# A graph network on one core: which engine's progress lets the next gather go, and how many pairs ahead it may run

## The chip, the cores and the metric

The kernel runs on one core of a Trainium2 chip. The metric is the device time of one execution in microseconds (us), lower is better. Engines are named as in the profile: PE (TensorE matmul; PEld its weight loads), DVE (VectorE), ACT (ScalarE), POOL (GpSimd), SP (SyncE). A line such as L1960 is a line of the kernel before.

## What is computed

3125 nodes with 256 features and 53125 edges, sorted by their destination. Four blocks follow each other, each on the layer-normed x and added to x: a graph attention layer with 8 heads, a mixture of 8 experts, a graph convolution of 5 layers, a second mixture. The change touches the first and the third. Cut to what matters:

```python
# attention: a score for each edge and head
alpha = einsum(h[src], a_src) + einsum(h[dst], a_dst) + sum(relu(edge_attr_3 @ edge_W.T + edge_b) * h[dst])
# ... leaky relu, softmax over the edges of a node, weighted sum of h[src]

# graph convolution, five times
xl  = h @ W[l] + b[l]
ee  = edge_attr_128 @ We[l] + be[l]
msg = norm * relu(xl[row] + ee)
agg = zeros_like(xl).at[col].add(msg)
conv = agg + relu(xl + root[l]) / deg[:, None]
h = relu(batch_norm(conv)) + h      # no relu in the last layer
```

## The kernel before, in words

Edges are padded to 416 tiles of 128 edges. A body of a loop takes 16 tiles, that is 8 pairs, in two halves of 4 pairs; 26 bodies make one pass over all edges. Every engine has its own written-out program of one pass, and engines meet at semaphores only; each engine takes its instructions in order. Pair n is pair u of body it, n = 8 it + u.

**Edge stage of a graph layer** (`graph_layer_edges`, five times). For pair n:

- POOL gathers the rows xl[row] of both tiles with two indirect DMAs (L1960) into two of the 16 places of `g.g`.
- PE makes the edge products (L1992, `product`), two pairs ahead of the adds.
- DVE adds gathered rows and products into `g.msg` (L2080, semaphore `raw`), makes the mask of the even tile (L2085, `hot`), and adds the sums of pair n-2 from PSUM into `k.agg` (L2093, `added`).
- ACT makes the mask of the odd tile (L2046, L2049, `act_hot`) and applies the ReLU to `g.msg` in place (L2064, `relu`).
- PE multiplies messages by masks, which sums them by destination (L2005, `summed`, two for each pair).
- SP loads the indices and edge features of a half for the next body once the half's rows have landed and its products are made.

DVE's order in one turn is: the message add of n, one add of sums of pair n-2, the mask, the second add of sums of pair n-2. PE's order is: products of n+2, sums of n, and in the second turn of a body the root tile (L2014).

What paces POOL is a wait ahead of each pair's gathers. `summed` starts at 16, so this one waits until the sums of pair n-4 are made:

```python
pool.wait_ge(g.summed, it * BODY + 2 * (u - WINDOW + 1) + BODY)
```

**Score stage** (`edge_scores`, once). POOL gathers rows of the table of h (L512) into `sc_g`, PE encodes the edge features (L533, `encoded`) and expands the destination's row (L544, `expanded`), ACT applies the ReLU (L587, `relu`), DVE multiplies both (L649, `multiplied`) and reduces by head (L627). The gathered rows are used only when a half is scored (`score_half`, L639 and L641, `scored`) and are kept in memory for a later stage by SP (`kept`). DVE makes the score of half 0 of a body after its sixth product (u = 5), that of half 1 at the body's end. POOL waits, at the start of a half, for the half's indices, for the scores and for the kept rows of the same half one body before, and ahead of each pair for the expansion of pair n-2.

The stage between (`attention_sums`) has the same matmuls with masks (L950), with POOL multiplying (L869) and no gathers.

Of the kernel before, what the change touches and what calls it, by code (L numbers as in the profile page):

```python
# [29 lines left out]
BODY = 16  # L30
# [9 lines left out]
GROW = HROW + HEADS  # L40
ACC = NP + P
LAG = 4
WINDOW = 4
SCORE_WINDOW = 2
LAYERS = 5
XROW = D + 2
PARTS = 3
# [381 lines left out]
def edge_scores(k):  # L429

    nc, a = k.nc, k.a
    PAIRS = BODY // 2
    EB, HB, RING = 4, 2, 4
    W = HALF * P
    with ExitStack() as c:
# [5 lines left out]
        g = sb("g", [P, BODY, GROW])  # L441
# [11 lines left out]
        consts, begun, encoded, relu, hot, expanded, multiplied, summed, raw, scored = map(sem, (  # L453
            "consts", "begun", "encoded", "relu", "hot", "expanded", "multiplied", "summed", "raw", "scored"))
# [5 lines left out]
        @block.sync  # L460
        def _(sp):
            def store(q, halves, rows):

                sp.wait_ge(scored, halves)
                sp.dma_start(rows, alpha[:, q * HALF:(q + 1) * HALF, :]).then_inc(al_out[q], 16)

            def rows_at(it, q):
                return k.e_rows[bass.ds(it, 1), :, q * HALF:(q + 1) * HALF, :].rearrange("a p t c -> p (a t) c")

            def keep(q, landed, rows):  # L470

                for j in range(q * HALF, (q + 1) * HALF):
                    sp.wait_ge(src_in[j], landed)
                sp.dma_start(rows, g[:, q * HALF:(q + 1) * HALF, :]).then_inc(kept[q], 16)

            with sp.Fori(0, ITERS - 1) as it:
                landed = sp.snap(it * 16 + 16)
                halves = [sp.snap(it * 2 + q + 1) for q in range(2)]
                out = [tile_rows(k.alpha_d, it * BODY + q * HALF, HALF) for q in range(2)]
                for q in range(2):  # L480
                    keep(q, landed, rows_at(it, q))
                    store(q, halves[q], out[q])
            for q in range(2):
                keep(q, ITERS * 16, rows_at(ITERS - 1, q))
            for q in range(2):
                store(q, ET // HALF - 1 + q, tile_rows(k.alpha_d, ET - BODY + q * HALF, HALF))
            for q in range(2):
                sp.wait_ge(al_out[q], ITERS * 16)
            for q in range(2):
                sp.wait_ge(kept[q], ITERS * 16)  # L490

        @block.gpsimd
        def _(pool):
            nc.gpsimd.iota(node[:], [[P, K]], base=0, channel_multiplier=1,
                           allow_small_or_imprecise_dtypes=True).then_inc(consts, 1)

            def gather(it, u, first):

                q = 2 * u // HALF
                if u % (PAIRS // 2) == 0:  # L500
                    pool.wait_ge(numbered, q + 1 if first else it * 2 + q + 1)
                    if not first:

                        pool.wait_ge(scored, it * 2 - 1 + q)
                        pool.wait_ge(kept[q], it * 16)
                if not first:
                    pool.wait_ge(expanded, it * PAIRS + u - SCORE_WINDOW + 1)
                elif u >= SCORE_WINDOW:
                    pool.wait_ge(expanded, u - SCORE_WINDOW + 1)
                pool.sem_inc(begun, 1)  # L510
                for j in (2 * u, 2 * u + 1):
                    nc.gpsimd.indirect_dma_start(  # L512
                        out=g[:, j, :], out_offset=None, in_=k.h_table[:, :],
                        in_offset=bass.IndirectOffsetOnAxis(ap=idx[:, q, j % HALF:j % HALF + 1], axis=0)
                    ).then_inc(src_in[j], 16)

            for u in range(PAIRS):
                gather(0, u, True)
            with pool.Fori(1, ITERS) as it:
                for u in range(PAIRS):  # L520
                    gather(it, u, False)
# [1397 lines left out]
def graph_layer_edges(k, l, tag):  # L1919


    nc, a, g = k.nc, k.a, k.gl
    EB, SB = 2, 8
# [5 lines left out]
    @block.sync  # L1929
    def _(sp):  # L1930
        def places(q, it):
            cols = bass.ds(it * (BODY * P) + q * HALF * P, HALF * P)
            return a["src_halves"][bass.ds(it * 2 + q, 1)].rearrange("a p j -> (a p) j"), a["ea128"][:, cols]

        def load_rows(q, of_idx):
            sp.dma_start(g.idx[:, q, :], of_idx).then_inc(g.idx_in[q], 16)

        def load_features(q, of_ea):
            sp.dma_start(g.ea[:, q, :], of_ea).then_inc(g.ea_in[q], 16)

        for s in g.of_nodes:
            sp.sem_clear(s)
        with sp.Fori(0, ITERS - 1) as it:
            at = [places(q, it + 1) for q in range(2)]
            landed = sp.snap(it * 16 + l * (16 * ITERS) + 16)
            used = [sp.snap(it * (BODY // 2) + HALF // 2 * (q + 1)) for q in range(2)]
            for q in range(2):

                for j in range(q * HALF, q * HALF + HALF):
                    sp.wait_ge(g.src_in[j], landed)  # L1950
                load_rows(q, at[q][0])
                sp.wait_ge(g.product, used[q])
                load_features(q, at[q][1])

    @block.gpsimd
    def _(pool):
        def gather(u):
            for j in (2 * u, 2 * u + 1):
                q = j // HALF
                nc.gpsimd.indirect_dma_start(  # L1960
                    out=g.g[:, j, :], out_offset=None, in_=k.xl_table[:, :],
                    in_offset=bass.IndirectOffsetOnAxis(ap=g.idx[:, q, j % HALF:j % HALF + 1], axis=0)
                ).then_inc(g.src_in[j], 16)

        for u in range(BODY // 2):
            if u % (HALF // 2) == 0:
                pool.wait_ge(g.idx_in[u // (HALF // 2)], l * (16 * ITERS) + 16)
                pool.sem_inc(g.begun, 1)
            if u >= WINDOW:
                pool.wait_ge(g.summed, 2 * (u - WINDOW + 1) + BODY)  # L1970
                pool.sem_inc(g.begun, 1)
            gather(u)
        with pool.Fori(1, ITERS) as it:
            for u in range(BODY // 2):
                if u % (HALF // 2) == 0:
                    pool.wait_ge(g.idx_in[u // (HALF // 2)], it * 16 + l * (16 * ITERS) + 16)

                pool.wait_ge(g.summed, it * BODY + 2 * (u - WINDOW + 1) + BODY)
                pool.sem_inc(g.begun, 1)
                gather(u)  # L1980

# [470 lines left out]
```

## Time and profile before

| | us |
|---|---|
| median of 3 runs | 5612.48 |
| lowest, highest | 5610.26, 5619.96 |
| profiled execution, its own time | 5610.26 |
| span in its profile | 5608.5 |
| score stage (65 to 705 us) | 640 |
| edge stage of one layer | 648 to 652 |

How to read it: the profile is one execution on the chip. The stages follow each other without overlap, so their lengths add up. Busy time of an engine is the sum of its instructions; what matters here is what ends an engine's idle time before an instruction, which the profile infers from the semaphores ("remote" is a release that it could not assign). The ends of matmuls are modelled.

### The profile page before, as it was taken

What the parts mean: (1) busy time and instruction counts of PE and PEld (TensorE: products, weight loads), DVE (VectorE), ACT (ScalarE), POOL (GpSimd) and SP (SyncE); (2) the same over time, 40 slices, a digit from 0 to 9 for tenths busy, and PEclk for the clock granted to TensorE, in tenths of its full rate; (3) what the DMA queues carried; (4) which work ended last, traced back from release to release, by engine and by line L of the source; (5) the groups of instructions that cost most, each with busy time, mean ns of one, the idle gap of its engine ahead of it and who ended that gap; (6) DMA issues with size and microseconds to landing.
All of it is one profiled execution on the core that took longest, in us unless ns stands there. A gap on an engine that the chain in (4) does not pass through costs nothing. (4 is left out here: it accounts for less than half of the span.)

```text
span 5608.5 us, 95770 instructions
## 1 busy us (share of the span) xinstructions
PE 4171.8 (74%) x21956; PEld 3404.2 (61%) x21957; DVE 2992.6 (53%) x7137; ACT 2212.0 (39%) x4764; POOL 2966.1 (53%) x3174
## 2 busy tenths in 40 slices
PE   6888828779996777767777677776777767777588
PEld 4555517668885665656666566565666656566455
DVE  5555576652224555555555555555555555555634
ACT  2111136512223444434444344443444434444211
POOL 3666628624333665646666466664666646666142
PEclk8999959879998999989999898988989989999689
DMA  6676638536654444434444344443444434444332
GB/s 206 209 215 213 208 100 221 149 122 185 182 175 128 126 130 126 126 107 126 130 126 126 106 127 126 130 126 104 128 127 129 126 106 126 125 126 127 101 124 80
DMA packets 429338, 782.78 MB, mean 140 GB/s; under 512 B 212572, under 2 KB 269520, under 8 KB 412007
## 3 DMA queue, kind: packets, MB, share of 16 engines
q0 software_dynamic: 136704, 360.53, 23.2%
q1 hardware_dynamic: 281489, 402.18, 22.6%
q10 hardware_dynamic: 11094, 19.50, 1.2%
q8 instruction: 20, 0.33, 0.0%
q14 instruction: 31, 0.25, 0.0%
HBM read 669.16 MB, written 114.48 MB: 140 GB/s over the span
## 5 line engine op out<-in xcount | busy, mean ns | idle before, releaser
L1960 POOL DMA_INDIRECT g_g<-xl_table,g_idx x2080 | 1980.4, 952 | 1303.6 <-issue 548.9
L1992 PE MATMUL g_b<-g_we,g_ea 128*128 128x256 f32 x4160 | 1248.2, 427 | 582.8 <-DVE g_msg L2080 328.7
L2005 PE MATMUL g_b<-g_onehot,g_msg 128*128 128x128 f32 x8320 | 1259.6, 300 | 297.6 <-DVE agg L2093 134.1
L2005 PEld LDWEIGHTS g_b<-g_onehot,g_msg 128*128 128x128 f32 x8320 | 1169.6, 210 | 509.2 <-DVE agg L2093 340.7
L2080 DVE TENSOR_TENSOR g_msg<-g_g,g_b 128x512 f32<-128x512 f32 x1040 | 712.3, 685 | 1082.5 <-DMA g_g<-xl_table,g_idx 627.0
L1992 PEld LDWEIGHTS g_b<-g_we,g_ea 128*128 128x128 f32 x4160 | 784.2, 210 | 750.8 <-DVE g_msg L2080 380.9
L2093 DVE TENSOR_TENSOR agg<-agg,g_b 128x256 f32 x2080 | 862.9, 415 | 406.5 <-issue 172.7
L2046 ACT ACTIVATE g_away<-iota_row,dst_rel 128x128 f32<-128x128 f32 x1040 | 416.5, 400 | 1311.4 <-DMA g_g<-xl_table,g_idx 1138.9
L2064 ACT ACTIVATE g_msg<-g_msg 128x512 f32<-128x512 f32 x1040 | 646.1, 621 | 267.8 <-DVE g_msg L2080 192.1
L544 PE MATMUL sc_pe_h<-ae_h_rows,sc_onehot 128*128 x1664 | 467.4, 428 | 101.4 <-DVE sc_prod L649 95.2
L512 POOL DMA_INDIRECT sc_g<-h_table,sc_idx x416 | 406.4, 977 | 230.5 <-issue 104.3
L2049 ACT ACTIVATE g_onehot<-g_away,g_g 128x128 f32<-128x128 f32 x1040 | 513.1, 493 | 34.5
L544 PEld LDWEIGHTS sc_pe_h<-ae_h_rows,sc_onehot 128*128 128x128 f32 x1664 | 325.0, 206 | 202.3 <-issue 151.2
L1548 ACT ACTIVATE ex_hid<-ex_hp,ex_b 128x256 f32<-128x256 f32 (+1 forms) x320 | 164.9, 516 | 519.3 <-PE ex_hp L1504 502.6
L2085 DVE TENSOR_SCALAR g_onehot<-iota_row,dst_rel,g_g 128x128 f32<-128x128 f32 x1040 | 363.0, 349 | 7.8 <-issue 7.7
L1517 PE MATMUL ex_yp<-ex_w,ex_hid 128*128 128x256 f32 x1536 | 343.9, 383 | 5.0 <-ACT ex_hid L1548 4.8
L1504 PE MATMUL ex_hp<-ex_xt,ex_w 128*128 128x256 f32 (+1 forms) x1280 | 342.4, 426 | 1.3 <-issue 0.8
L587 ACT ACTIVATE sc_enc<-sc_pe_e 128x512 f32<-128x512 f32 x208 | 116.7, 596 | 528.4 <-remote 178.0
L1517 PEld LDWEIGHTS ex_yp<-ex_w,ex_hid 128*128 128x128 f32 x1536 | 289.5, 191 | 49.1 <-issue 5.3
L869 POOL TENSOR_TENSOR at_msg<-at_g,at_attn 128x256 f32<-128x256 f32 x416 | 242.3, 617 | 139.8 <-DMA at_g<-e_rows 109.6
L950 PE MATMUL at_ps<-at_onehot,at_msg 128*128 128x128 f32 x1664 | 237.7, 292 | 84.0 <-POOL at_msg L869 41.6
L1504 PEld LDWEIGHTS ex_hp<-ex_xt,ex_w 128*128 128x128 f32 x1280 | 245.6, 192 | 88.4 <-issue 59.7
(306 smaller groups left out, 3440.5 us busy)
## 6 DMA issues: line engine op xcount, KB each, us to landing
g_ea<-in_ea SPq DMA_DIRECT2D x260, 512.0 KB
ex_w<-in_f_w SPq DMA_DIRECT2D x80, 1024.0 KB
e_rows<-sc_g SPq DMA_DIRECT2D x52, 1088.0 KB
at_g<-e_rows SPq DMA_DIRECT2D x104, 544.0 KB, 4.5
g_g<-xl_table,g_idx POOLq DMA_INDIRECT x2080
xl_table<-g_rows SPq DMA_DIRECT2D x25, 640.0 KB, 3.9
sc_rel<-rel_row ACTq DMA_DIRECT2D x52, 256.0 KB
sc_g<-h_table,sc_idx POOLq DMA_INDIRECT x416
```

Of the source, the lines that this page charges most:

```text
L512: nc.gpsimd.indirect_dma_start(out=g[:, j, :], out_offset=None, in_=k.h_table[:, :], in_offset=bass.IndirectOffsetOnAxis(ap=idx[:, q, j % ...
L544: last = nc.tensor.matmul(pe_h[u % HB][:, i, 0:HROW], onehot[:, q, b, (at + i) * P:(at + i + 1) * P], k.h_rows[:, bass.ds(blocks[2 * u + i ...
L1504: last = nc.tensor.matmul(hp[m % HB][:, 0:R], w1[:, s, kk * F + m * P:kk * F + (m + 1) * P], xt[:, s, kk, :], start=(kk == 0), stop=(kk == ...
L1517: last = nc.tensor.matmul(yp[b % 2][:, 0:D], hid[:, m, b * P:(b + 1) * P], w2[:, s, m * D:(m + 1) * D], start=(m == 0), stop=(m == M - 1))
L1960: nc.gpsimd.indirect_dma_start(out=g.g[:, j, :], out_offset=None, in_=k.xl_table[:, :], in_offset=bass.IndirectOffsetOnAxis(ap=g.idx[:, q, ...
L1992: last = nc.tensor.matmul(ep[u % EB][:, i * D:(i + 1) * D], g.ea[:, q, (at + i) * P:(at + i + 1) * P], g.we[:], start=True, stop=True)
L2005: last = nc.tensor.matmul(ps[u % (SB // 2)][:, at:at + P], g.msg[:, j, b * P:(b + 1) * P], g.onehot[:, j, :], start=True, stop=True)
L2046: nc.scalar.activation(g.away[:, j // 2 % 2, :], k.iota_row[:], ACT.Abs, bias=k.dst_rel[:, bass.ds(it * BODY + j, 1)], scale=-1.0).then_in ...
L2049: nc.scalar.activation(g.onehot[:, j, :], g.away[:, j // 2 % 2, :], ACT.Relu, bias=g.g[:, j, D:D + 1], scale=g.g[:, j, D + 1:XROW]).then_i ...
L2064: nc.scalar.activation(m, m, ACT.Relu).then_inc(g.relu, 1)
L2080: nc.vector.tensor_tensor(g.msg[:, 2 * u:2 * u + 2, :], g.g[:, 2 * u:2 * u + 2, 0:D], ep[u % EB][:, 0:2 * D].rearrange("p (a d) -> p a d", ...
L2093: nc.vector.tensor_tensor(window, window, ps[u % (SB // 2)][:, i * D:(i + 1) * D] .rearrange("p (b n) -> p b n", b=K), ALU.add).then_inc(g ...
```

## The change

Both stages get one window of five pairs, and POOL waits for another engine's progress. In a layer, gather n waits for the message add (DVE, `raw`, which starts at 2) of pair n-5, and in all bodies but the first also for both masks of pair n-8, which read the place that it overwrites. In the score stage, gather n waits for the product (DVE, `multiplied`, which starts at 4) of pair n-5; the waits at the start of a half stay.

```diff
-WINDOW = 4
-SCORE_WINDOW = 2
+WINDOW = 5
@@ edge_scores, on POOL
                 if not first:
-                    pool.wait_ge(expanded, it * PAIRS + u - SCORE_WINDOW + 1)
-                elif u >= SCORE_WINDOW:
-                    pool.wait_ge(expanded, u - SCORE_WINDOW + 1)
+                    pool.wait_ge(multiplied, it * PAIRS + u - WINDOW + 1 + RING)
+                elif u >= WINDOW:
+                    pool.wait_ge(multiplied, u - WINDOW + 1 + RING)
@@ graph_layer_edges, on POOL, first body
             if u >= WINDOW:
-                pool.wait_ge(g.summed, 2 * (u - WINDOW + 1) + BODY)
+                pool.wait_ge(g.raw, u - WINDOW + 1 + EB)
@@ graph_layer_edges, on POOL, the other bodies
-                pool.wait_ge(g.summed, it * BODY + 2 * (u - WINDOW + 1) + BODY)
+                pool.wait_ge(g.raw, it * (BODY // 2) + u - WINDOW + 1 + EB)
+                pool.wait_ge(g.hot, it * (BODY // 2) - BODY // 2 + u + 1)
+                pool.wait_ge(g.act_hot, it * (BODY // 2) - BODY // 2 + u + 1 + 2)
```

## Rows read from the trace of the kernel before

**Rows 1.** Table by stage: PE, PEld, DVE, ACT, POOL busy, clock, DMA share, GB/s.

```profile
65.00:705.00 640.00, 527.04 (x2080) 348.27 (x2080) 364.81 (x677) 116.66 (x208) 406.20 (x416) 0.92 0.68 210
...
2465.00:3113.00 648.00, 480.81 (x2696) 403.93 (x2696) 351.20 (x876) 314.58 (x674) 396.01 (x416) 0.92 0.44 126
```

**Rows 2.** Groups of instructions: gathers of one layer, then three of the page.

```profile
L1960 POOL DMA_INDIRECT g_g<-xl_table,g_idx x416 | 396.0, 952 | 251.4 <-issue 108.5 <-PE g_b L2005 85.2 <-remote 57.6
...
L2080 DVE TENSOR_TENSOR g_msg<-g_g,g_b 128x512 f32<-128x512 f32 x1040 | 712.3, 685 | 1082.5 <-DMA g_g<-xl_table,g_idx 627.0
...
L2093 DVE TENSOR_TENSOR agg<-agg,g_b 128x256 f32 x2080 | 862.9, 415 | 406.5 <-issue 172.7
...
L2085 DVE TENSOR_SCALAR g_onehot<-iota_row,dst_rel,g_g 128x128 f32<-128x128 f32 x1040 | 363.0, 349 | 7.8 <-issue 7.7
```

**Rows 3.** Timeline of POOL in layer 1: start, length, what ended the idle time.

```profile
2279.64 0.95 POOL L1960 DMA_INDIRECT g_g<-xl_table,g_idx  x1 [2.25 <-remote]
...
2289.07 0.94 POOL L1960 DMA_INDIRECT g_g<-xl_table,g_idx  x1 [2.25 <-remote]
...
2301.41 0.94 POOL L1960 DMA_INDIRECT g_g<-xl_table,g_idx  x1 [2.66 <-remote]
...
2310.16 0.95 POOL L1960 DMA_INDIRECT g_g<-xl_table,g_idx  x1 [0.30 <-issue]
2313.68 0.94 POOL L1960 DMA_INDIRECT g_g<-xl_table,g_idx  x1 [2.58 <-remote]
```

**Rows 4.** List of waits over the whole span, POOL's gathers.

```profile
POOL g_g L1960 <- remote: 381.6, 156, 42.8
...
POOL g_g L1960 <- PE g_b L2005: 373.1, 193, 2.8
```

**Rows 5.** Timeline of DVE and PE in the same cycle.

```profile
2299.73 0.69 DVE L2080 TENSOR_TENSOR g_msg<-g_g,g_b 128x512 f32<-128x512 f32 x1 [2.38 <-issue]
...
2301.77 0.68 DVE L2080 TENSOR_TENSOR g_msg<-g_g,g_b 128x512 f32<-128x512 f32 x1
...
2307.57 1.08 PE L2005 MATMUL g_b<-g_onehot,g_msg 128*128 128x128 f32 x8
...
2308.83 1.13 PE L1992 MATMUL g_b<-g_we,g_ea 128*128 128x256 f32 x4 [0.17 <-issue]
...
2309.82 1.15 PE L2005 MATMUL g_b<-g_onehot,g_msg 128*128 128x128 f32 x8
...
2313.03 0.42 DVE L2093 TENSOR_TENSOR agg<-agg,g_b 128x256 f32 x1 [0.95 <-remote]
```

**Rows 6.** The start of layer 1: span of the gathers, then the timeline.

```profile
L1960 POOL DMA_INDIRECT g_g<-xl_table,g_idx x2080: 940/946/1179, 1761.2 to 5220.9; - x190
...
1769.48 1.65 PE L1992 MATMUL g_b<-g_we,g_ea 128*128 128x256 f32 x4
...
1771.11 0.41 DVE L2093 TENSOR_TENSOR agg<-agg,g_b 128x256 f32 x1
...
1775.31 0.69 DVE L2080 TENSOR_TENSOR g_msg<-g_g,g_b 128x512 f32<-128x512 f32 x1 [3.17 <-remote]
...
1776.18 0.95 POOL L1960 DMA_INDIRECT g_g<-xl_table,g_idx  x1 [2.65 <-PE g_b L2005]
```

**Rows 7.** Timeline of the stage without gathers, where POOL multiplies.

```profile
851.13 0.97 DVE L966 TENSOR_TENSOR agg<-agg,at_ps 128x256 f32 x2 [0.20 <-PE at_ps L950]
```

**Rows 8.** Timeline of the score stage.

```profile
307.90 0.69 DVE L627 TENSOR_REDUCE sc_dots<-sc_prod 128x16 f32<-128x528 f32 x1
...
308.40 2.05 PE L544 MATMUL sc_pe_h<-ae_h_rows,sc_onehot 128*128 x8
...
308.85 0.23 DVE L641 SCALAR_TENSOR_TENSOR sc_alpha<-sc_dots 128x64 f32<-128x64 f32 x1
...
313.00 0.70 DVE L649 TENSOR_TENSOR sc_prod<-sc_enc,sc_pe_h 128x528 f32<-128x528 f32 x1 [3.92 <-remote]
...
313.69 0.94 POOL L512 DMA_INDIRECT sc_g<-h_table,sc_idx  x1 [2.39 <-remote]
```

## The prediction

> **What bounds the kernel now.** I read the page first, then the table of stages, then the timeline of one layer and of the score stage, engine by engine. The change touches two kinds of stage: the score stage (65 to 705 us) and the edge stage of each of the five layers (648 to 652 us each). The table [rows 1] shows that no engine fills either: in a layer POOL is busy 396 of 648 us, PE 481, DVE 351, ACT 315, and the DMA engines have a share of 0.44. So the stages are bound by a chain of waits, and the period has to be read from the engine that starts the chain: POOL, which issues the gathers.
>
> One gather takes 0.95 us, and the next starts 0.30 us after its end [rows 2, 3]: 1.25 us each, 2.50 us for a pair of tiles. A layer has 208 pairs in 648 us, 3.11 us a pair; the score stage 208 pairs in 640 us, 3.08 us. The difference, 0.61 us a pair in a layer, is POOL standing still: six or eight gathers without a pause, then a pause of 2.2 to 2.7 us. [Rows 3] shows both lengths: restarts 12.27 us apart with eight gathers between, and 9.43 us with six. (4 x 2.50 - 0.30 + 2.6 = 12.3.) The list of waits names sums of PE and "remote" for them [rows 4].
>
> The pause is strange, and everything hangs on it. POOL at 2313.68 is let go by the sums of the pair four before. Those matmuls were over at 2308.65 (2307.57 + 1.08), while POOL was still busy until 2311.11 (2310.16 + 0.95 [rows 3]). DVE, which adds the same sums, starts only at 2313.03, 4.4 us after the matmuls; two later groups of PE (2308.83 and 2309.82) are over before that too [rows 5]. At the start of a layer, where nothing is left over from before, it looks the same: the products of the fourth pair are over at 1771.13, DVE starts on them at 1775.31, and POOL, which had stopped 2.65 us before, restarts at 1776.18 [rows 6]. So news from PE reaches the others late, and in a bunch, some 1.8 us after POOL has stopped issuing. Where no gathers run, DVE follows PE with 0.20 us of idle time, although POOL multiplies there all the time [rows 7]. The score stage has it as well: matmuls over at 310.45, DVE at 313.00, POOL at 313.69 after 2.39 us without a gather [rows 8]. My reading: as long as POOL issues gathers back to back, PE's increments are held back after the first few microseconds, and they come through when POOL pauses. No row shows news of DVE or ACT held back, and I take it that it isn't.
>
> The Trainium skill ("Perfetto Trace Analysis", the TensorE part of its instruction lifecycle) says that the end shown for a matmul is an estimate and that the update goes out only when PSUM has acknowledged the write; by that the 4.4 us could lie inside the matmul. The sum would be the same by either, since only the arrival counts.
>
> **The change, part by part.** It removes no work. Gathers, matmuls, bytes stay.
>
> *Layers, the wait.* Before, gather n waits for the sums (PE) of pair n-4. After, it waits for the message add (DVE) of pair n-5. The add of a pair comes about one ReLU and one group of matmuls ahead of its sums, so POOL may run further ahead: when PE's news is missing from the sums of pair m on, DVE still adds up to m+2 and POOL may issue up to m+7 instead of m+3. That takes away the stall where POOL waits for PE. It goes on as a longer run of gathers, and by the reading above a longer run is a longer time without news from PE.
>
> *Layers, the new period.* POOL must still pause now and then, because the adds need products from PE and the add of sums queued between them on DVE. A pause now has these parts: 1.8 us from the last gather's end until PE's news comes (2311.11 to 2313.03, less 0.1 for DVE's own start [rows 3, 5]); then DVE does what it was held at. If it stood at the message add, that is 0.69 us; if at the add of sums, it is 0.41 + 0.34 + 0.41 + 0.69 = 1.9 us [rows 2, 5]; then 0.7 us until POOL starts (2313.03 to 2313.68). So 3.2 or 4.4 us, 3.8 in the middle, where it was 2.2 to 2.7. A pause serves D pairs, and the period is 2.50 + (pause - 0.30)/D. D is the number of adds that DVE makes from one delivery to the next. With data already there, it makes one each 2.04 us (2299.73 to 2301.77 [rows 5]), against 2.5 us before, when it waited for the landing (627 us of such waits [rows 2], which this change does hide). How long does news flow after a delivery? Before, one delivery let POOL go at 2301.41, so it came at about 2300.8, and what was over at 2308.65 was held: less than 8 us. That is at most four adds, and one more whose product is already in. D = 5: 2.50 + 3.5/5 = 3.20. D = 4 gives 3.38, D = 6 3.08. Before, D was 3 or 4. I take 3.22: the loop turns of DVE and a TensorE that is idle for longer pull D below 5 sometimes. The granted clock of a layer is 0.92 now [rows 1], and a product group takes 1.65 us at a layer's start, after a gap, against 1.13 in the middle [rows 5, 6], so a colder stretch eats part of an add. Cost: (3.22 - 3.11) x 208 x 5 = +115 us.
>
> *Layers, the two new waits* (the masks of pair n-8, by DVE and ACT): eight pairs back is long done. They are instructions of POOL's sequencer, which runs ahead while a gather is busy 0.95 us, so nothing inside a run; without that cover, 0.1 us a pair, +100 us at the very most. I take 0. They stand ahead of the gather, and nothing but gathers is queued behind them.
>
> *Score stage.* Before, gather n waits for the expansion (PE) of pair n-2. After, for the product (DVE) of pair n-5. At the start of a half the old waits for the scored half and the kept rows stay, and they hold the lead to 3 pairs on every second half. The stall before is 2.39 us, and by (2.39 - 0.30)/(3.08 - 2.50) one comes each 3.6 pairs. The new pause: 1.7 (311.30 to 313.00) + 0.70 (the product) + 0.7 = 3.1 us, and up to 4.3 at a half's start, where DVE's sum and the scoring follow (307.90 to 309.08 [rows 8]). PE needs 527/208 = 2.5 us a pair here [rows 1], more than DVE in a layer, so D is 4 or 5: 2.50 + 2.8/4.5 = 3.12 without the halves, 3.39 at 4.3 us. I take 3.25: (3.25 - 3.08) x 208 = +35 us.
>
> Everything else (tables, softmax, mixtures, the norm between the layers) has its own semaphores: 0.
>
> Sum against the profiled execution's own 5610.3 us, which is 2 us below the median: 5610 + 115 + 35 = 5760 us.
>
> **Rivals.**
> *Gathers become the bound (faster).* If PE's news is only late by a bounded 4 or 5 us and needs no pause of POOL, then five pairs of lead cover it and POOL never stops: 2.50 to 2.60 us a pair, since DVE's work is 351/208 = 1.7 us and PE's under 2.4 [rows 1]. That is -(0.51 to 0.61) x 1040 - (0.48 to 0.58) x 208 = -630 to -755 us, 4930 us in the middle. For it: POOL's wait is the one visible wait, and no other engine is near its limit. Against: runs end with several groups delivered together, and only in the pause; the ten-gather run at a layer's start held the news as well [rows 6]. The Trainium skill ("Trainium Kernel Development and Optimization", Best Practices) says to buffer so that DMA overlaps compute; a deeper lead is that, and by that rule this rival would win. The rows on landing agree, the rows on PE's news do not. 0.12.
>
> *Fewer pauses outweigh longer ones (a little faster).* D of 6 or 7 at a pause of 3.2 to 3.8: 2.98 to 3.08 a pair, -30 to -135 us in the layers, -10 in the score stage: 5540 us. It decides if news flows for 9 us or more after a delivery; at a layer's start it flowed for some 9 (first gather 1761.2; the first sums are added at 1771.11 [rows 6]), after a pause of 2.66 us for less than 8. 0.14.
>
> *No difference.* Longer runs and longer pauses cancel, or the lead is never used: D = 5 at 3.2 us is 3.08. 5610 us. 0.07.
>
> *Much slower.* PE goes cold in each cycle and D is 4 with a 4.4 us pause: 3.53 a pair, +435 us, 6050 or more. 0.07.
>
> *My forecast:* 0.60, in itself 5640 to 5960.
>
> **How the numbers follow.** 0.2%, 11 us, is about what a measurement of this kernel can tell. Faster 0.12 + 0.14 = 0.26, same 0.07, slower 0.60 + 0.07 = 0.67. The range leaves out the first rival and the end of the last: 5480 to 6000 us. It holds both signs, because D is a whole-number affair of a cycle that I can't see before it runs.
>
> **What would show it.** In the timeline of POOL: runs of ten to twelve gathers and pauses of 3.2 to 4.4 us, released by a DVE message add and no longer by PE. Waits of DVE for landings almost gone, and in their place DVE waits for PE's products and sums, up to 8 us long. PE's matmuls the same in number, with longer gaps and a granted clock at or below 0.92. POOL idle before a gather in a layer up from 251 [rows 2] to some 275 us. The score stage 665 to 690 us long, a layer 660 to 690. Wrong would be: POOL without pauses (then the first rival), or pauses as short as before at longer runs (the second), or DVE following PE's matmuls at once though gathers run back to back (then the reading of late news itself falls).

## Result and the profile after

The changed kernel takes 6055.01 us (6051.58 to 6076.91), the kernel before beside it 5613.02: a ratio of 1.0793 [1.0767, 1.0821], 442 us slower. I had forecast slower, but 5760 us, and the range ended at 6000. The profiled execution took 6070.75 us, its span is 6069.0, 460 us above the profile before; the stages below add up to 466.

The table by stage (score stage and second layer, columns as in [rows 1]) shows where it went:

```profile
65.00:870.00 805.00, 554.35 (x2080) 366.57 (x2080) 365.86 (x677) 118.68 (x208) 400.43 (x416) 0.81 0.55 168
2685.00:3392.00 707.00, 502.80 (x2694) 437.39 (x2695) 353.41 (x877) 304.05 (x676) 394.40 (x416) 0.84 0.41 115
```

The score stage went from 640 to 805 us (+165, forecast +35), the five layers from 3249 to 3550 (+301, forecast +115), 3.40 us a pair. The counts are the same, so is POOL's busy time; PE is busy 22 us more in a layer, at a granted clock of 0.84 instead of 0.92.

The groups of the layers, after (against [rows 2]):

```profile
L1959 POOL DMA_INDIRECT g_g<-xl_table,g_idx x2080 | 1974.6, 949 | 1586.4 <-DVE g_onehot L2086 635.1 <-issue 580.7 <-DVE g_msg L2081 282.2
...
L2094 DVE TENSOR_TENSOR agg<-agg,g_b 128x256 f32 x2080 | 869.4, 418 | 1214.3 <-remote 706.2 <-PE g_b L2006 301.8 <-issue 201.4
...
L2081 DVE TENSOR_TENSOR g_msg<-g_g,g_b 128x512 f32<-128x512 f32 x1040 | 712.3, 685 | 567.9 <-PE g_b L1993 203.7 <-remote 180.9 <-PE g_b L2006 75.0
```

POOL is idle 283 us more than before, nearly the whole loss of the layers, and DVE's work releases it now. DVE waits 58 us for landings where it waited 627; in its place it waits 1214 us before the add of sums, 406 before the change. The landing was hidden, and late news from PE took its place.

One cycle of a layer, after (start, length, what ended the idle time; against [rows 3, 5]):

```profile
2400.77 1.05 PE L2006 MATMUL g_b<-g_onehot,g_msg 128*128 128x128 f32 x8
...
2403.42 1.05 PE L2006 MATMUL g_b<-g_onehot,g_msg 128*128 128x128 f32 x8
...
2406.72 0.95 POOL L1959 DMA_INDIRECT g_g<-xl_table,g_idx  x1 [0.30 <-issue]
2408.48 0.42 DVE L2094 TENSOR_TENSOR agg<-agg,g_b 128x256 f32 x1 [5.80 <-remote]
...
2409.41 0.68 DVE L2081 TENSOR_TENSOR g_msg<-g_g,g_b 128x512 f32<-128x512 f32 x1
...
2410.46 2.07 PE L2006 MATMUL g_b<-g_onehot,g_msg 128*128 128x128 f32 x8 [5.11 <-DVE agg L2094]
...
2411.03 0.94 POOL L1959 DMA_INDIRECT g_g<-xl_table,g_idx  x1 [3.37 <-DVE g_onehot L2086]
```

DVE's add at 2408.48 takes the sums of the group at 2400.77, over at 2401.82, 6.7 us earlier; by then the next group (over at 2404.47) is waiting too. So the news is held until POOL has stopped (2407.67), as before. Then come two adds of sums and a message add, over at 2410.09, and POOL restarts at 2411.03, 3.37 us after its last gather. The profile puts this wait down to the mask (L2086), the event that came last before it. The message add is what ends it: in each of the 251 stops over 1.5 us, POOL starts 0.82 to 0.96 us after the message add of the pair five before is over, and the mask that it also waits for was made over 9 us earlier. PE has stood 5.11 us, and its next group takes 2.07 us instead of 1.05.

The score stage, after (against [rows 8]):

```profile
306.51 0.70 DVE L648 TENSOR_TENSOR sc_prod<-sc_enc,sc_pe_h 128x528 f32<-128x528 f32 x1 [8.61 <-remote]
...
310.62 0.23 DVE L640 SCALAR_TENSOR_TENSOR sc_alpha<-sc_dots 128x64 f32<-128x64 f32 x1
...
311.80 0.95 POOL L511 DMA_INDIRECT sc_g<-h_table,sc_idx  x1 [7.87 <-DVE sc_alpha L640]
...
323.86 0.70 DVE L648 TENSOR_TENSOR sc_prod<-sc_enc,sc_pe_h 128x528 f32<-128x528 f32 x1 [5.88 <-remote]
...
332.90 0.69 DVE L648 TENSOR_TENSOR sc_prod<-sc_enc,sc_pe_h 128x528 f32<-128x528 f32 x1
...
333.16 0.94 POOL L511 DMA_INDIRECT sc_g<-h_table,sc_idx  x1 [3.95 <-DVE sc_prod L648]
334.41 0.95 POOL L511 DMA_INDIRECT sc_g<-h_table,sc_idx  x1 [0.30 <-issue]
...
343.08 0.94 POOL L511 DMA_INDIRECT sc_g<-h_table,sc_idx  x1 [7.73 <-DVE sc_prod L648]
```

A body of eight pairs takes 343.08 - 311.80 = 31.3 us. 14 gathers run without a stop, then pair 7 waits 3.95 us, then pair 0 of the next body waits 7.73 us, although the window would let it go (the product of the pair five before, at 332.90, is over at 333.60).

### The profile page after: what moved, and what is told of

The parts are those of the page before. It is cut to its first block and busy times, and to the rows that moved or that the text cites. A ratio compares the mean times of both kernels' runs of the same rounds, so it can differ in the third digit from the quotient of the medians.

```text
span 6069.0 us, 97065 instructions
## 1 busy us (share of the span) xinstructions
PE 4321.2 (71%) x21956; PEld 3597.1 (59%) x21957; DVE 3000.5 (49%) x7137; ACT 2162.7 (36%) x4764; POOL 2953.9 (49%) x3174
## 3 DMA queue, kind: packets, MB, share of 16 engines
q0 software_dynamic: 136704, 360.53, 22.1%
## 5 line engine op out<-in xcount | busy, mean ns | idle before, releaser
L2006 PE MATMUL g_b<-g_onehot,g_msg 128*128 128x128 f32 x8320 | 1384.0, 321 | 776.6 <-ACT g_msg L2065 491.8
L2006 PEld LDWEIGHTS g_b<-g_onehot,g_msg 128*128 128x128 f32 x8320 | 1312.8, 231 | 972.8 <-DVE agg L2094 755.3
L1993 PE MATMUL g_b<-g_we,g_ea 128*128 128x256 f32 x4160 | 1297.8, 442 | 273.4 <-DVE g_msg L2081 162.3
L1993 PEld LDWEIGHTS g_b<-g_we,g_ea 128*128 128x128 f32 x4160 | 846.1, 226 | 406.9 <-DVE g_msg L2081 192.1
L543 PE MATMUL sc_pe_h<-ae_h_rows,sc_onehot 128*128 x1664 | 494.6, 448 | 243.6 <-DVE sc_prod L648 238.2
L543 PEld LDWEIGHTS sc_pe_h<-ae_h_rows,sc_onehot 128*128 128x128 f32 x1664 | 343.2, 217 | 351.0 <-issue 293.8
L2061 ACT ACTIVATE g_start<-g_b,g_rootb 128x128 f32<-128x128 f32 x260 | 81.1, 363 | 868.1 <-remote 868.1
L2086 DVE TENSOR_SCALAR g_onehot<-iota_row,dst_rel,g_g 128x128 f32<-128x128 f32 x1040 | 359.9, 346 | 4.3 <-issue 4.2
L648 DVE TENSOR_TENSOR sc_prod<-sc_enc,sc_pe_h 128x528 f32<-128x528 f32 x208 | 146.2, 703 | 435.8 <-remote 280.1
```

The costliest lines, as they stand in the source:

```text
L543: last = nc.tensor.matmul(pe_h[u % HB][:, i, 0:HROW], onehot[:, q, b, (at + i) * P:(at + i + 1) * P], k.h_rows[:, bass.ds(blocks[2 * u + i ...
L1993: last = nc.tensor.matmul(ep[u % EB][:, i * D:(i + 1) * D], g.ea[:, q, (at + i) * P:(at + i + 1) * P], g.we[:], start=True, stop=True)
L2006: last = nc.tensor.matmul(ps[u % (SB // 2)][:, at:at + P], g.msg[:, j, b * P:(b + 1) * P], g.onehot[:, j, :], start=True, stop=True)
```

## Experiments

All runs in one table. Ratio: to the kernel before on the same chip. Score part: from the first gather of the score stage to the first of layer 1. Layer: from a layer's first gather to the next layer's first, mean of four, so it holds some 58 us of node work too; the expectations speak of the gathers' own span, which is that much less in a layer (645 before, 701 changed) and 636 (before) or 790 us in the score stage. Stops: POOL's pauses over 0.9 us in a layer, from one gather's end to the next one's start, and their mean; where there is a fill, it lies inside the pause and is counted in it. Held: DVE's idle time before the message add and the add of sums that the list of waits names "remote" (late news can also be listed under PE, so it compares only roughly between kernels). The last three columns are from the profiled executions, in us.

| run | ratio | score part | layer | stops | held |
|---|---|---|---|---|---|
| before | 1 | 1696 | 703.3 | 64 x 2.20 | 298 |
| changed | 1.0793 [1.0767, 1.0821] | 1857 | 763.7 | 58 x 3.12 | 887 |
| score stage only | 1.0294 [1.0276, 1.0312] | 1859 | 703.9 | 65 x 2.18 | 307 |
| layers only | 1.0504 [1.0483, 1.0525] | 1697 | 763.5 | 56 x 3.17 | 899 |
| mask waits only | 1.0072 [1.0055, 1.0088] | 1697 | 712.4 | 66 x 2.24 | 325 |
| changed, stop every 4 pairs | 1.0340 [1.0321, 1.0359] | 1724 | 736.7 | 56 x 2.74 | 1112 |
| changed, stop every 2 pairs | 1.1257 [1.1238, 1.1276] | 1878 | 821.0 | 103 x 2.66 | 61 |
| plain loads | 0.8154 [0.8141, 0.8168] | 1709 | 504.2 | 58 x 2.14 | 0 |
| plain loads, four a pair | 0.8716 [0.8698, 0.8733] | 1706 | 565.6 | 36 x 1.73 | 0 |
| sums 5 | 1.0007 [0.9997, 1.0016] | 1706 | 712.6 | 64 x 2.34 | 910 |
| sums 7, expansion 4 | 1.0208 [1.0192, 1.0223] | 1795 | 709.1 | 66 x 2.15 | 935 |
| message add 4, product 3 | 1.0533 [1.0515, 1.0550] | 1723 | 761.2 | 56 x 3.15 | 912 |
| score early | 1.0126 [1.0109, 1.0142] | 1771 | 703.9 | 63 x 2.22 | 317 |
| fill 512 | 1.0102 [1.0085, 1.0119] | 1706 | 724.7 | 54 x 1.83 | 259 |
| fill 512, sums 5, expansion 3 | 1.0015 [1.0005, 1.0025] | 1727 | 700.8 | 40 x 1.49 | 492 |
| changed with fill 512, expansion 5 | 1.0342 [1.0325, 1.0359] | 1856 | 709.1 | 41 x 1.69 | 661 |
| fill 128, sums 5 | 1.0085 [1.0068, 1.0102] | 1696 | 715.4 | 64 x 2.16 | 865 |
| fill 384, sums 5 | 1.0042 [1.0027, 1.0056] | 1699 | 709.8 | 51 x 1.90 | 632 |
| fill 512, sums 5 | 0.9973 [0.9960, 0.9987] | 1699 | 699.5 | 42 x 1.43 | 501 |
| two fills of 256, sums 5 | 0.9966 [0.9953, 0.9979] | 1696 | 701.6 | 36 x 1.41 | 468 |

Chips differ: five of these (stop every 2 pairs, both of plain loads, sums 5, fill 512) ran beside a kernel before of 5660 to 5666 us, 1% over the others, so of these the ratio is what compares.

**The change in its parts.** The first kernel has the score stage's lines alone, the second the layers' alone, the third the kernel before with the two mask waits added and its own window kept.

```diff
                 pool.wait_ge(g.summed, it * BODY + 2 * (u - WINDOW + 1) + BODY)
+                pool.wait_ge(g.hot, it * (BODY // 2) - BODY // 2 + u + 1)
+                pool.wait_ge(g.act_hot, it * (BODY // 2) - BODY // 2 + u + 1 + 2)
```

> The change in the score stage alone; the layers wait as before. If the two stages don't touch each other: the score stage is 805 us long as in the changed kernel against 640, so 5613 + 165 = 5778 us. If part of the loss in one stage is carried over by the other (a colder TensorE, queues left full), the two parts will not add up to the 442 us of the whole change.

> The change in the layers alone; the score stage waits as before. The five edge stages are 3550 us long in the changed kernel against 3249, so 5613 + 301 = 5914 us if the stages are independent.

> The kernel before with the two mask waits of the change added on POOL, and nothing else. My theory (late news from PE): they are long satisfied and run under the gathers, 5613 us, within 5. The rival that the added instructions of POOL cost time themselves: 0.1 to 0.3 us a pair over 1040 pairs, 5720 to 5900 us.

The score stage alone costs 160 us, the layers alone 284: together 444, as the whole change. The mask waits cost 39 us, where I had said 0:

```profile
L1960 POOL DMA_INDIRECT g_g<-xl_table,g_idx x2080 | 1982.0, 953 | 1342.0 <-issue 509.1 <-PE g_b L2007 331.9 <-remote 284.0
```

POOL's idle time is 38.4 us over [rows 2] (1303.6). Some 34 us of it are in the stops: 330 of them against 321, with a mean of 2.24 us against 2.20. Within a run the usual gap is still 0.30 us, so the cover holds there. At a restart POOL starts 0.73 us after DVE's add of the same sums, where it was 0.66 (medians); that the two waits are uncovered there fits this, and why there are more stops is not shown. That leaves 245 us for the new releaser; the run below with the message add at four pairs has it too, 761 against 712 us a layer, five times 49.

**Stops put in on purpose.** In the changed kernel POOL waits for its own last gather to land, ahead of every fourth pair, then of every second.

```diff
+                if u % 4 == 0:
+                    pool.wait_ge(g.src_in[(2 * u - 1) % BODY], it * 16 + l * (16 * ITERS) + (16 if u else 0))
```

> The changed kernel with one more wait: ahead of every fourth pair POOL waits until its own last gather has landed, in both stages, so that it stands still for some 2.7 us after at most eight gathers. Theory of late news: the runs of up to 14 or 18 gathers are gone, news from PE comes through each 12.4 us, and the period is (4 x 2.50 - 0.30 + 2.7)/4 = 3.10 us a pair: layers about 3230 to 3300 us, score stage 640 to 690, total 5610 to 5700 us, so a wait that is added makes the kernel some 350 us faster. Rival, that a lead given by DVE's progress is what costs (or that PE is simply slowed by gathers in flight): the pause comes on top of what is lost already, 6055 us or more.

> The changed kernel with POOL made to stop ahead of every second pair until its own last gather has landed (the run before did it ahead of every fourth, 5804 us). Theory (PE's news needs a stop of POOL, and the price of a stop is its length, about 2.6 us): 2.50 + 2.3 / 2 = 3.65 us a pair, layers of 760 us, score stage 750, in all 6250 us (6100 to 6350): more stops bring no more, since one in four pairs already lets the news through. Rival (what the longer runs lose is lost by late news at any length of run, so each further stop pays): under 5800 us. Should the stop be shorter because the landing of two pairs comes sooner, 3.3 to 3.4 us a pair, 6000 us.

A wait added every four pairs makes the changed kernel 251 us faster (5804; I had expected 5610 to 5700), about half of it in the score stage, which gives back 133 of its 161 us, half in the layers. Every two pairs costs more than I expected, 6378 us. DVE's two groups there:

```profile
L2098 DVE TENSOR_TENSOR agg<-agg,g_b 128x256 f32 x2080 | 862.9, 415 | 204.6 <-issue 149.5 <-PE g_b L2010 27.0 <-remote 21.4
L2085 DVE TENSOR_TENSOR g_msg<-g_g,g_b 128x512 f32<-128x512 f32 x1040 | 713.7, 686 | 1869.2 <-DMA g_g<-xl_table,g_idx 1781.4 <-remote 39.3 <-PE g_b L1997 30.1
```

With runs of four gathers hardly anything is held (61 us), with runs of eight 1112 us. But with four DVE waits 1781 us for landings, behind which late news would not show. The trace of the changed kernel tells it more directly, by DVE's waits of over 0.3 us for the sums of PE. Where the sums were over less than 4 us after POOL's restart, 133 waits ended within 0.3 us of them and 3 came over 1.5 us late; where they were over later than 6 us after it, 2 and 121 (restarts after a stop of over 1.5 us; one turn in eight is left out, in which DVE itself is idle for 1.2 us ahead of its add). So after a restart PE's news comes through for 4 to 6 us, three to five gathers, and is then held.

**What holds the news.** The kernel before, its gathers of the layers made plain loads of fixed rows by POOL; then each load in two of 64 rows, so that POOL has no gap. Both leave the indirection out, so their rows are not the edges' rows.

```diff
-                nc.gpsimd.indirect_dma_start(
-                    out=g.g[:, j, :], out_offset=None, in_=k.xl_table[:, :],
-                    in_offset=bass.IndirectOffsetOnAxis(ap=g.idx[:, q, j % HALF:j % HALF + 1], axis=0)
+                nc.gpsimd.dma_start(g.g[:, j, :], k.xl_table[j * P:(j + 1) * P, :]).then_inc(g.src_in[j], 16)
```

> The kernel before with the indirect gathers of the five layers made plain loads of fixed rows, issued by POOL at the same places behind the same waits (it leaves out the indirection: bytes, places and semaphores are the same, the rows are not). Theory (it is the indirect gather's work on POOL that holds PE's news back): DVE follows PE within 0.3 us, no idle time of 3 us and more before L2093 or L2080 by remote, and a layer is bound by PE and the chain, 2.3 to 2.6 us a pair, 480 to 540 us, in all 4770 to 5070 us. Rival 1 (any DMA traffic into the core's memory, or POOL's queue, holds it): the same bunches, layers of 600 us and more, 5370 to 5650 us. Rival 2 (the lateness is in PE's own end, whoever else works): as rival 1, with DVE's waits of 4 us still there.

> The run with plain loads in the layers (4622 us, 504 us from one layer's first load to the next's), each load cut in two of 64 rows, so that POOL issues four a pair (the indirection is left out as there, the bytes are the same). There POOL was busy only 1.06 of each 1.75 us, with a gap of 0.7 us in each pair, so it is open whether the kind of transfer or the density of POOL's work lets PE's news through. If a load of 64 rows takes POOL as long as one of 128 (0.54 us), four take 2.2 us and POOL works without a gap. Theory A (it is the indirect kind): DVE still follows PE at once, waits by remote before the add of sums under 50 us in all, a layer 2.2 us a pair or 515 us from start to start, 4680 to 4720 us. Theory B (any dense issue on POOL holds the news): bunches and stops again, remote waits of 200 us and more, 570 us a layer or more, over 4950 us. If a load of 64 rows takes POOL only half as long, nothing changes and the run tells nothing.

4622 us, 0.8154, below the 4770 to 5070 that I had expected. In the timeline of the first, PE, DVE and POOL:

```profile
2064.40 1.05 PE L2002 MATMUL g_b<-g_onehot,g_msg 128*128 128x128 f32 x8
...
2065.55 0.42 DVE L2090 TENSOR_TENSOR agg<-agg,g_b 128x256 f32 x1
...
2066.04 1.06 POOL L1960 DMA_DIRECT2D g_g<-xl_table  x2 [0.69 <-PE g_b L2002]
```

The sums are over at 2065.45 and POOL, released by them, starts at 2066.04; the add at 2065.55 belongs to the pair before. In each of POOL's 271 stops over 0.9 us ahead of a pair that waits for sums, it starts 0.58 or 0.59 us after them; in the kernel before the median is 4.7 us. PE's news is prompt. In the second, POOL issues 23 loads in 11.88 us without a gap:

```profile
2159.60 11.88 POOL L1961 DMA_DIRECT2D g_g<-xl_table  x23
...
2163.40 1.08 PE L2004 MATMUL g_b<-g_onehot,g_msg 128*128 128x128 f32 x8
```

These sums are over at 2164.48, and the loads of the pair four later, which wait for them, start at 2165.30, in the midst of the run. Nothing is held in either run. My price for the second (4700) was 230 us too low, since its loads come later and DVE waits 494 us for them; its 566 us a layer come near the other theory's line, its waits don't. It is the indirect gather's work on POOL that holds PE's news, not POOL's density nor the traffic: the queue list has 136704 packets and 360.53 MB on the software queue before, the same packets and 360.55 MB with plain loads. The Trainium skill ("DMA: Bandwidth & Descriptors", SWDGE vs HWDGE vs iDMA) puts direct and indirect transfers from GpSimd on the same software path; by that alone both would act alike. Here they share the queue, but a gather keeps POOL 0.95 us, a load 0.54, and only the gather holds the news.

**Lead or releaser.** Longer leads by PE's own news, and shorter ones by DVE's.

```diff
-WINDOW = 4
-SCORE_WINDOW = 2
+WINDOW = 7
+SCORE_WINDOW = 4
```

> The kernel before with a lead of five pairs instead of four in the layers, still released by the sums of PE (score stage as before). It tells the length of the lead from the engine that releases. Theory (the lead's length is what costs: runs of eight to ten gathers, but only 3.5 to 4 pairs get done for each delivery of news): layers of 670 to 700 us, 5720 to 5870 us. Rival (the releaser costs, as POOL now waits behind DVE; the same pauses of 2.2 us at longer runs pay): 2.50 + 1.9 / 4.5 = 2.92 us a pair, 5410 us. A result within 30 us of the kernel before says that the lead isn't used at all, as the sums of four pairs back are always the news that came last.

> The changed kernel with its leads shortened by steps: four pairs in the layers (released by the message add, with both mask waits), three in the score stage (released by the product). The stages don't influence each other, so each is read by itself. Theory (what costs is how far POOL may run beyond the last news of PE): runs of at most eight gathers, so layers of 655 to 675 us (before 648, before with the mask waits 652 to 655, changed 709) and a score stage of 645 to 690 us (before 640, changed 805); the time is 1.01 to 1.03 of the kernel before. Rival (it is the engine that releases, whatever the lead): layers of 690 us and more and a score stage over 740, 1.06 and more.

> The kernel before with a lead of seven pairs in the layers, still released by the sums (PE), and four pairs by the expansion (PE) in the score stage. Theory (the releaser doesn't matter; what counts is how far POOL may run past the last sums it has news of, and the message add four pairs back stands for sums up to seven pairs back): layers of 685 to 710 us, as with the message add at four pairs (697), and the score stage between three (664) and five (789), 690 to 760 us. In all 1.04 to 1.07 of the kernel before. Rival (the releaser is the cause; PE's own news keeps POOL near PE whatever the lead): layers of 645 to 660 us, and the score stage under 680.

The two stages answer in opposite ways, so each theory held in one of them. In the layers the releaser costs: leads of 4, 5 and 7 pairs by the sums give 703, 713 (on the slower chip, ratio 1.0007) and 709 us a layer, by the message add 4 and 5 pairs give 761 and 764. My theory for the run with 7, that the add only stands for a longer lead, fell. POOL's stops explain it: 2.15 us with 7 pairs by the sums, 3.15 with 4 by the add, while the number of pairs from stop to stop is 3.2 to 3.7 in all. Whoever waits for PE itself restarts as soon as the bunch comes; whoever waits for DVE's add waits for what DVE must do first. DVE's group with 7 pairs by the sums:

```profile
L2093 DVE TENSOR_TENSOR agg<-agg,g_b 128x256 f32 x2080 | 863.5, 415 | 955.1 <-remote 635.5 <-PE g_b L2005 226.1 <-issue 88.9
```

The longer lead removed the waits for landings there too, and the held news filled their place: time neither lost nor won.

In the score stage the lead costs: 2, 3, 4 and 5 pairs by the expansion give 1696, 1727, 1795 and 1856 us, by the product 3 and 5 give 1723 and 1857.

**The half's start.** The run of the score stage alone, with the score of half 0 one product earlier:

```diff
-                    if u == PAIRS // 2 + 1:
+                    if u == PAIRS // 2:
                         score_half(it, 0, first)
```

> The run with the score stage's change alone (5776 us, its score stage 790 us by the gathers), but DVE makes the score of a half 0 one pair earlier, after the fifth product of a body instead of the sixth. In that run POOL stops twice in each body of eight pairs: 3.8 us ahead of pair 7, and 7.3 to 7.9 us ahead of pair 0 of the next body, which waits for this score. Theory (the second stop lasts as long as DVE needs from the third product, which let pair 7 go, to the sixth, ahead of the score): one product step of 2.3 to 2.5 us less per body, 26 x 2.4 = 62 us less, 5710 us (5695 to 5730), stops ahead of pair 0 of 5 us. Rival (the stop is only where the late news shows; it comes when it comes): within 15 us of 5776.

5688 us, 88 less than 5776, where one product step had been priced at 62. POOL's gathers:

```profile
302.16 1.35 POOL L513 DMA_INDIRECT sc_g<-h_table,sc_idx  x1 [3.72 <-DVE sc_prod L650]
...
310.90 1.00 POOL L513 DMA_INDIRECT sc_g<-h_table,sc_idx  x1 [3.11 <-DVE sc_alpha L642]
...
329.40 1.35 POOL L513 DMA_INDIRECT sc_g<-h_table,sc_idx  x1 [3.61 <-DVE sc_prod L650]
...
332.84 0.94 POOL L513 DMA_INDIRECT sc_g<-h_table,sc_idx  x1 [0.84 <-DVE sc_prod L650]
...
338.15 1.01 POOL L513 DMA_INDIRECT sc_g<-h_table,sc_idx  x1 [3.11 <-DVE sc_alpha L642]
```

The long stop shrank from 7.7 to 3.1 us, with 0.8 elsewhere, and a body from 31.3 to 27.25 us. So the wait for the half's score makes the time: pair 7 goes once product 2 is made, and pair 0 behind it needs the score, which came after product 5.

**Room between gathers.** A fill by POOL, into a place that nobody reads, ahead of each pair in the layers (0.54 us for 512 columns, 0.22 for 128).

```diff
         def gather(it, u):
+            nc.gpsimd.memset(g.idle[:, 0:512], 0.0).then_inc(g.filled, 1)
             for j in (2 * u, 2 * u + 1):
```

> The kernel before with a fill of 128x512 by POOL (into a place that nobody reads, some 0.5 us) ahead of each pair's two gathers in the layers: the same mean rate that the kernel has now, but even instead of in runs. Theory (only a stop of some 1.5 us and more lets PE's news through): POOL still stops after four pairs, a cycle is longer by four fills, 3.11 + 0.5 = 3.6 us a pair, 6130 us (6050 to 6250). Rival (it is the rate: a gap of 0.8 us in each pair is enough): the stops of 2.2 us vanish, 3.0 to 3.15 us a pair, 5500 to 5650 us, and DVE's idle time before L2093 falls under 200 us.

> The kernel before with a lead of five pairs (sums) and the fill of 0.54 us ahead of each pair in the layers, and a lead of three pairs by the expansion in the score stage. Theory (spaced gathers let the news through, so that a longer lead is used at last): the waits for landings (1075 us with the fill and four pairs) fall under 400 us and a layer comes near POOL's own bound, 2 x 1.25 + 0.54 + 0.1 = 3.15 us a pair, 655 to 665 us. Rival (the longer lead only brings later news, as it did without the fill): 670 to 690 us. Score stage, theory: within 10 us of 640 to 646; rival 660 and more.

> The changed kernel with the fill of 0.54 us by POOL ahead of each pair in the layers, and in the score stage a lead of five pairs released by the expansion (PE) instead of the product. Layers, theory (with a gap of 0.8 us in each pair some of PE's news gets through, so that evenly spaced gathers lose less to late news): 670 to 695 us although POOL works 0.54 us a pair more, against 709 in the changed kernel; rival (only full stops count): 800 us. Score stage, theory (PE's own news as releaser keeps POOL from running ahead of it, as five pairs did in the layers in the run before): 640 to 670 us; rival (five pairs of lead cost there whoever releases): 750 us and more.

> The kernel before with a lead of five pairs (sums) and a short fill (128x128, 0.2 us) ahead of each pair in the layers; score stage as before. Theory (the share of time in which POOL works on no gather sets how late the news is): between no fill and the long one, 3.05 to 3.15 us a pair, layers of 635 to 655 us, 0.99 to 1.01 of the kernel before. Rival (a gap must pass some length before it lets anything through): the fill is only added to each pair, 3.11 + 0.2, layers of 690 us, 1.03 and more.

> The kernel before with a lead of five pairs (sums) and the fill of 0.54 us ahead of each pair in the layers, score stage left as before: the best stages of the runs so far put together. Theory (stages add up): layers of 642 us against 648, so 5 x 5.5 = 28 us less, 0.995 of the kernel before (0.993 to 0.998), although POOL does 560 us of work that nobody needs. Rival (the 642 us were the chip of that run): 1.000 within 0.002.

> As the run with a fill of 512 columns and five pairs of lead, but the fill in two halves, 256 columns (0.3 us) ahead of each of a pair's gathers: POOL's work a pair is nearly the same, the gaps are even, 0.6 us each instead of 0.3 and 0.8. Theory (what counts is the share of time in which no gather is worked on): 640 to 660 us a layer, 0.99 to 1.01. Rival (what counts is the length of a gap, and 0.6 us lets less through than 0.8): 670 us and more, 1.02 and more.

> The kernel before with five pairs of lead (sums) and a fill of 128x384 (0.43 us) ahead of each pair in the layers, score stage as before. A fill of 0.22 us gave 656 us a layer, one of 0.54 us 642. Theory (more room between gathers lets more news through, until POOL's own work is the bound, 2.50 + 0.43 + 0.1 = 3.03 us a pair): 640 to 650 us, 0.995 to 1.001 of the kernel before. Rival (0.43 us lets as much through as 0.54, so only POOL's own work counts): 3.05 us a pair, 634 us or less, 0.990.

In the kernel before, the fill gave 5725 us (1.0102). Neither theory had it: "only a full stop counts" wanted 6130 us, "the rate counts" no stops and 5500 to 5650. In that run PE, DVE and POOL:

```profile
2345.09 1.08 PE L2009 MATMUL g_b<-g_onehot,g_msg 128*128 128x128 f32 x8
...
2347.34 0.95 POOL L1964 DMA_INDIRECT g_g<-xl_table,g_idx  x1 [0.31 <-issue]
...
2349.36 0.42 DVE L2097 TENSOR_TENSOR agg<-agg,g_b 128x256 f32 x1 [1.28 <-PE g_b L2009]
2349.45 0.53 POOL L1961 MEMSET g_idle<- 128x512 f32 x1 [1.17 <-PE g_b L2009]
```

The add at 2349.36 and the fill at 2349.45 wait for the sums that are over at 2346.17: 3.2 us late, where it was 4.4 [rows 5], and once more only after POOL has stopped (2348.29). In the changed kernel the same fill takes a layer from 764 to 709 us, with 0.54 us more work in each pair. With five pairs by the sums and the fill, the waits for landings fall from 1075 to 268 us, so the lead is used, and a layer takes 699.5 us, under the 703.3 before, and 5595.31 us in all (0.9973): 0.3% less than the kernel before, with 561 us of work that nobody needs. Two fills of half the size do as well (0.9966), so it needs no single long gap.

The news is still late there: in DVE's waits of over 0.3 us for sums that had been over for 0.6 us or more, it comes 3.5 us after the sums (median), against 4.6 us with five pairs and no fill. But it no longer needs a stop of POOL. The share of these waits that ends while a gather is busy, or in a gap of under 1 us, is 2% with five pairs and no fill, 15% with 128 columns, 39% with 384, 70% with 512 and 67% with two fills of 256. The layers follow it: 128, 384 and 512 columns give 715, 710 and 700 us, although POOL's own bound at 384 is lower. Why the share rises so late stays open.

## Why the prediction was wrong

**Right.** The reading: PE's news is held while POOL gathers back to back, and mostly comes when POOL pauses (the runs with plain loads); in the changed kernel 22% of the late waits ended with no stop. The direction, the landing waits that vanish, DVE as the releaser, longer DVE waits (up to 8.7 us), a lower clock.

**The pause, right in size and partly by luck.** It was to be 3.2 us where DVE stands at the message add and 4.4 us at the add of sums; the layers have a mean of 3.12. In the 251 stops over 1.5 us, DVE stood at the message add in 101 (1.3 us from the last gather's end to DVE's start, 1.5 us more to POOL's, medians) and at the add of sums in 150 (0.2 and 3.0 us). So the news came sooner than the 1.8 us of the sum, and the part behind it was longer than 2.6.

**Wrong, the pairs per pause.** "How long does news flow after a delivery? ... less than 8 us. That is at most four adds, and one more" gave D = 5. I took an upper bound for the value. The trace shows 4 to 6 us. Measured are 58 stops for 208 pairs, D = 3.6, seven gathers to a run where I had said ten to twelve, and it did not grow with the lead (3.2 to 3.7 with four to seven pairs). By my own formula 2.50 + (3.12 - 0.30) / 3.6 = 3.28 us a pair; gaps of 0.4 to 0.9 us within the runs, 18 us a layer where there were 2, make it 3.37. That is the 701 us of a layer. My 3.22 had D = 5 and a pause of 3.8; the shorter pause hid part of what the wrong D costs.

**Wrong, the mask waits.** "I take 0": 39 us. I named the cover (the sequencer runs ahead while a gather is busy); a place without it was there too, the restart after each pause, which accounts for a part.

**Wrong, the score stage.** "Up to 4.3 at a half's start" took the wait there for one product and a score. It spans the products from the window's to the score's, three of them, 7.7 us, once in each body: the largest relative miss, 165 us for 35. The waits at the half's start were in the code that I read, and a lead of 5 beside a lead of 3 should have been walked through pair by pair.

**The rivals.** "Gathers become the bound" fell: a deeper lead was never worth anything while the news was held. With plain loads the like of it came true. "Much slower" gave the right total (6050) with D = 4 and a 4.4 us pause; the layers had D = 3.6 and 3.1 us, and the rest was the score stage.

## What to carry to other kernels

Before a window is deepened, ask whose news moves it: an engine that waits for the late engine itself restarts one step earlier than one that waits for a third engine's work on that news. A second wait that stands at a fixed place in a body (a half's score, a kept buffer) turns a longer lead into a longer stop there; walk one body through with both leads. And where a producer's bursts delay the signals that it waits for, spaced work can do as well as the same work back to back, here 0.3% better.

## What the runs showed of the hardware

Indirect gathers issued back to back by POOL hold PE's semaphore news from 4 to 6 us after a restart on (133 prompt and 3 late waits before, 2 and 121 after); plain loads on the same queue don't (0 held, also without a gap for 11.88 us). With five pairs of lead, a fill of 0.54 us ahead of each pair lets the news come without a stop in 70% of the late waits, against 2%, yet still 3.5 us late. What inside the chip does it, no run shows.

POOL's fill slows one of DVE's operations. The mask (L2089) in the run with fill 512:

```profile
L2089 DVE TENSOR_SCALAR g_onehot<-iota_row,dst_rel,g_g 128x128 f32<-128x128 f32 x1040 | 494.2, 475 | 4.3 <-issue 4.2
```

475 ns against 349 [rows 2], while the message add (686 against 685) doesn't move. The Trainium skill ("GPSIMD Engine Reference", Specifications) says that the two share their interfaces to SBUF and contend for some of DVE's instructions; the trace agrees for the mask alone.
